# New instruction orders in a fused attention and feed-forward kernel, with the last unit's x2 kept in PSUM and the head's sends rearranged

### What is the reference?

```python
def reference(x, Wq, Wk, Wv, Wg, Wo, lepe_w, lepe_b, kernel, s_in, s_k, bias):
    # x: (32, 256, 128) f32; 8 heads of 16
    x = x + attn(layernorm(x))
    x = x + ffn(layernorm(x))
    return x

def attn(h):
    q, k, v, g = h @ Wq.T, h @ Wk.T, h @ Wv.T, h @ Wg.T      # q, k, v split in heads
    q, k = rope(q), rope(k)
    kv, ksum, vsum = einsum('bshd,bshe->bhde', k, v), k.sum(1), v.sum(1)
    num = einsum('bshd,bhde->bshe', q, kv) * scale + vsum
    den = einsum('bshd,bhd->bsh', q, ksum) * scale + seq_len
    o = num / den + conv5_depthwise(v, lepe_w, lepe_b)
    return (o * g) @ Wo.T

def ffn(h):
    xq = (bf16(h) / s_in).astype(float8_e4m3fn)
    kq = (kernel / s_k).astype(float8_e4m3fn)
    return bf16((xq @ kq) * (s_in * s_k)) + bias
```

### What was edited?

Three things change, and no instruction is added or taken away.

1. A view `x2_end` is laid over the first 128 columns of each tile of the PSUM tensor `p_num`. The last unit's residual writes x2 there and not to SBUF, and the sums (`stats2`), the scaling (`end_norm2`) and the final sum (`end_fin`) of the last unit read it there.
2. SyncE's list begins with the two halves of the first x, the identity and the k table, then the second x, the q table and the columns; before, the identity came first and the tables came between the later loads of x.
3. The orders of the lists of all five engines are new, from the head to the tail (SyncE and three of the lists are shown in part).

```diff
+        x2_end = p_num[:, :, 0:D]
...
-            sp.dma_start(ident[:], ident_c).then_inc(ident_in, 16)
             load_first_x(0)
             load_first_x(1)
+            sp.dma_start(ident[:], ident_c).then_inc(ident_in, 16)
+            sp.dma_start(turn_k_narrow[:], turn_k_c).then_inc(turn_k_in, 16)
             load_x(1)
+            sp.dma_start(turn_q[:], turn_q_c).then_inc(turn_q_in, 16)
+            sp.dma_start(columns[:], columns_c).then_inc(c_in, 16)
+            load_x(2)
+            sp.dma_start(w_o[:], w_o_c).then_inc(w_o_in, 16)
             sp.dma_start(ffn_in[:], ffn_c).then_inc(f_in, 16)
-            load_x(2)
-            sp.dma_start(turn_k_narrow[:], turn_k_c).then_inc(turn_k_in, 16)
             load_x(3)
-            sp.dma_start(turn_q[:], turn_q_c).then_inc(turn_q_in, 16)
             load_x(4)
-            sp.dma_start(columns[:], columns_c).then_inc(c_in, 16)
             load_x(5)
             swap_q(0)
-            sp.dma_start(w_o[:], w_o_c).then_inc(w_o_in, 16)
...
# VectorE, the last unit
-                nc.vector.tensor_tensor(ob[:, LAST % 3, half], x2[:, LAST % 4, half], yc[:, s, half],
+                nc.vector.tensor_tensor(ob[:, LAST % 3, half], x2_end[:, half], yc[:, s, half],
                                         ALU.add).then_inc(end_ob_done[j], 1)
...
-                    last = nc.vector.tensor_scalar(h2[:, LAST % 3, t], x2[:, LAST % 4, t], stats[:, t, 1:2],
+                    last = nc.vector.tensor_scalar(h2[:, LAST % 3, t], x2_end[:, t], stats[:, t, 1:2],
                                                    rs2[:, s, t:t + 1], ALU.subtract, ALU.mult)
...
-                nc.vector.tensor_tensor(x2[:, u % 4, part], p_proj if j is None else p_end_proj[j],
+                nc.vector.tensor_tensor(x2[:, u % 4] if j is None else x2_end[:, part], p_proj if j is None else p_end_proj[j],
                                         xs[:, u % NX, part], ALU.add).then_inc(x2_done, 1)
...
-                    pair = x2[:, u % 4, TPB * b:TPB * (b + 1)].rearrange("p a d -> p d a")
+                    x2_unit = x2[:, u % 4] if j is None else x2_end
+                    pair = x2_unit[:, TPB * b:TPB * (b + 1)].rearrange("p a d -> p d a")
...
# VectorE's order, a part of the middle
             conv_tap(8, 0)
-            turn_q_unit(9)
-            conv_tap(8, 1)
             mask_kv(8)
-            add_lepe(7)
+            conv_tap(8, 1)
+            residual(7)
             conv_tap(8, 2)
-            gate(7)
-            stats1(12)
             turn_k_unit(9)
...
# TensorE's order, a part of the middle
+            attend(7)
+            ffn(5, is_small, (k_turned_done, count(8)))
             transpose_v(8, (tap_done[-1], count(7)))
-            attend(7)
-            project_q(9, (hT_done, count_first(9)))
             project_g(7, (x2_done, count_last(6)))
-            ffn(5, is_small, (k_turned_done, count(8)))
-            key_value(8, (kvs_done, count(7)))
             transpose_t1(7, (t2_done, count_last(6)))
             project_v(9, (yb_done, count(5)))
+            key_value(8, (kvs_done, count(7)))
+            project_o(7, (oT_done, count_last(7)))
+            project_k(9, (v_done, count(9)))
+            project_q(9, (hT_done, count_first(9)))
             sum_v(8, (t1_done, count_last(7)))
...
# TensorE's order, the tail
+            project_o(15, (t2_done, count_last(15, j=0)), j=0)
             ffn(13, is_small, (yb_done, count(12)))
-            project_o(15, (t2_done, count_last(15, j=0)), j=0)
             project_o(15, (tap_done[-1], count(15)), j=1)
             transpose_h2(14, (oT_done, count_last(15, j=0)))
             ffn(14, is_small, (yb_done, count(13)))
             end_transpose_h2(0, (oT_done, count_last(15, j=1)))
+            end_transpose_h2(1, (yb_done, count(14)))
             end_ffn(0, is_small, (t2_done, count_last(15, j=1)))
-            end_transpose_h2(1, (yb_done, count(14)))
             end_ffn(1, is_small, (end_q8_done[0], 1))
```

More of the change, by code:

```diff
@@ L351, in _ @@
             swap_q(7)
+            store(1)
+            load_x(10)
             load_x(11)
-            store(1)
+            turn_h2(5)
+            load_x(12)
             swap_q(8)
-            turn_h2(5)
+            turn_h2(6)
+            load_x(13)
+            swap_q(9)
             store(2)
             store(3)
[L358 to L361, removed]
             store(4)
@@ L568, in _ @@
             conv_middle(4)
             move_y(1)
-            var_eps2(2)
+            norm2(2)
+            move_v(5)
             norm1(7)
-            move_v(5)
-            norm2(2)
             move_hT(6)
-            conv_middle(5)
-            conv_outer(5)
             quantise_if_small(2, is_small)
             var_eps1(8)
+            conv_outer(5)
+            move_y(2)
+            conv_middle(5)
             var_eps2(3)
-            move_y(2)
+            norm1(8)
+            move_v(6)
@@ L581, in _ @@
             norm2(3)
-            move_v(6)
             move_hT(7)
             conv_middle(6)
-            quantise_if_small(3, is_small)
             conv_outer(6)
             var_eps2(4)
+            quantise_if_small(3, is_small)
             move_y(3)
-            norm1(8)
+            norm2(4)
+            var_eps2(5)
             move_v(7)
-            norm2(4)
             var_eps1(9)
             move_hT(8)
+            norm2(5)
+            quantise_if_small(4, is_small)
+            conv_outer(7)
@@ L594, in _ @@
+            move_y(4)
             conv_middle(7)
[L595 to L598, removed]
+            move_v(8)
             norm1(9)
-            move_v(8)
+            quantise_if_small(5, is_small)
+            move_hT(9)
+            move_y(5)
             var_eps1(10)
-            norm2(5)
-            move_hT(9)
+            conv_outer(8)
+            var_eps2(6)
             conv_middle(8)
-            conv_outer(8)
@@ L606, in _ @@
-            quantise_if_small(5, is_small)
-            var_eps2(6)
-            move_y(5)
+            move_v(9)
+            norm2(6)
             norm1(10)
[L610 to L615, removed]
+            round_identity()
             conv_outer(9)
+            conv_middle(9)
             quantise_if_small(6, is_small)
             var_eps2(7)
-            conv_middle(9)
+            move_hT(10)
@@ L622, in _ @@
             move_v(10)
+            var_eps1(12)
+            norm1(11)
+            conv_outer(10)
             move_hT(11)
+            conv_middle(10)
+            quantise_if_small(7, is_small)
+            var_eps1(13)
+            move_y(7)
             norm1(12)
-            quantise_if_small(7, is_small)
-            conv_outer(10)
-            conv_middle(10)
+            move_v(11)
             var_eps2(8)
-            move_y(7)
-            move_v(11)
+            norm1(13)
+            move_hT(12)
             norm2(8)
-            var_eps1(13)
-            move_hT(12)
-            norm1(13)
+            conv_outer(11)
+            conv_middle(11)
+            var_eps2(9)
+            quantise_if_small(8, is_small)
             var_eps1(14)
[L636 to L639, removed]
             move_y(8)
@@ L808, in _ @@
             add_bias(1)
+            pow1(8)
+            final_sum(1)
             pow2(3)
-            pow1(8)
-            add_q(5)
-            final_sum(1)
+            add_bias(2)
             sum_outer(5)
@@ L816, in _ @@
             add_q(6)
-            add_bias(2)
-            add_bias(3)
[L819 to L823, removed]
+            pow2(5)
+            sum_outer(6)
+            add_k(7)
+            pow1(9)
+            final_sum(2)
+            add_bias(3)
+            add_q(7)
             final_sum(3)
-            add_q(7)
             sum_outer(7)
+            add_k(8)
+            pow2(6)
             pow1(10)
-            add_k(8)
+            add_bias(4)
             add_q(8)
-            pow2(6)
-            add_bias(4)
+            sum_outer(8)
+            add_k(9)
+            add_bias(5)
+            pow2(7)
             final_sum(4)
@@ L834, in _ @@
             add_q(9)
-            add_k(9)
-            sum_outer(8)
-            pow2(7)
+            sum_outer(9)
             pow1(12)
-            add_bias(5)
-            sum_outer(9)
+            add_k(10)
             add_bias(6)
-            add_k(10)
             final_sum(5)
+            pow1(13)
+            add_q(10)
             pow2(8)
-            add_q(10)
+            sum_outer(10)
+            add_k(11)
             final_sum(6)
-            pow1(13)
-            add_k(11)
-            sum_outer(10)
             add_q(11)
@@ L852, in _ @@
             pow2(9)
+            pow1(14)
             add_bias(7)
-            pow1(14)
             add_q(12)
-            add_bias(8)
             final_sum(7)
             sum_outer(11)
+            add_bias(8)
+            add_q(13)
+            add_k(13)
             pow2(10)
             pow1(15)
-            add_k(13)
+            sum_outer(12)
```

(228 more changed lines are left out.)

215 lines of the change are left out of this document (95 added, 120 removed).

### What did one profiled run look like?

The page is one execution under the profiler, slowest core; times in us unless marked ns, Lnnn a source line. Parts: engine busy times, 40 slices in busy tenths (PEclk is TensorE's granted clock), DMA queues, the critical chain, the costliest instruction groups (busy, mean ns, idle before and its releaser), DMA issues.

```text
span 164.2 us, 3725 instructions
## 1 busy us (share of the span) xinstructions
PE 152.6 (93%) x1079; PEld 125.1 (76%) x1079; DVE 149.8 (91%) x270; ACT 122.4 (75%) x332; POOL 132.9 (81%) x157
## 2 busy tenths in 40 slices
PE   7999999999999899999989999999999999999620
PEld 2487897988879586988969797988888898886400
DVE  0899999989999898999998899999899999999992
ACT  3369875869989487869879998685998577667831
POOL 1086399898788699989999879899999998789970
PEclk9999999999999999999999999999999999999965
DMA  5933222324211407147262414213211703333413
GB/s 145 300 123 80 68 66 52 78 40 116 50 55 32 134 1 188 41 96 190 38 204 55 145 45 133 66 32 89 77 64 36 191 4 96 74 91 125 165 68 128
DMA packets 16391, 15.52 MB, mean 95 GB/s; under 512 B 8944, under 2 KB 10352, under 8 KB 16368
## 3 DMA queue, kind: packets, MB, share of 16 engines
q1 hardware_dynamic: 15936, 14.99, 32.7%
q10 hardware_dynamic: 432, 0.26, 0.5%
HBM read 5.02 MB, written 4.19 MB: 56 GB/s over the span
## 4 chain that ended last, share of the span: by engine, by line
PE 75%; ACT 6%; POOL 5%; DMA 5%; issue 4%; DVE 3%; ACTq 0%; POOLq 0%; DVEq 0%
PE bank L1427 8%; PE bank L1465 8%; PE bank L1438 8%; PE p_num L1487 8%; PE bank L1418 7%; PE p_num L1479 7%; PE bank L1447 7%; PE bank L1506 6%; DMA h2T<-h 5%; PE bank L1455 4%; PE bank L1496 4%; PE bank L1410 4%; PE bank L1394 3%; ACT h L488 2%; PE bank L1548 2%
## 5 line engine op out<-in xcount | busy, mean ns | idle before, releaser
L1078 DVE SCALAR_TENSOR_TENSOR acc<-bank,columns,acc 128x510 f32<-128x510 f32 (+1 forms) x48 | 35.3, 734 | 0.5 <-ACT outer L456 0.3
L426 ACT ACTIVATE h<-xs,nmr,rs 128x128 f32<-128x128 f32 x60 | 24.6, 485 | 2.3 <-POOL nmr L708 2.3
L488 ACT ACTIVATE h<-x,nmr,rs 128x128 bf16<-128x128 f32 x60 | 24.6, 482 | 1.7 <-POOL nmr L719 1.7
L761 POOL TENSOR_TENSOR acc<-acc,outer 128x508 f32<-128x508 f32 x16 | 20.3, 1269 | 5.1 <-DVE acc L1078 5.1
L705 POOL TENSOR_TENSOR rs<-ve,minus_half 128x4 f32<-128x4 f32 x15 | 15.2, 1012 | 9.3 <-ACT ve L417 9.2
L752 POOL TENSOR_TENSOR k<-k_turned 128x512 f32<-128x512 f32 x16 | 20.4, 1273 | 1.9 <-DVE k_turned L1063 1.9
L745 POOL TENSOR_TENSOR qT<-q_turned,q_swapped 128x512 f32<-128x512 f32 x16 | 20.4, 1276 | 0.5 <-DMA q_swapped<-q_turned 0.5
L1063 DVE TENSOR_TENSOR k_turned<-bank,turn_k 128x1024 f32<-128x1024 f32 x16 | 19.5, 1216 | 1.2 <-PE bank L1427 1.0
L1051 DVE TENSOR_TENSOR q_turned<-bank,turn_q 128x1024 f32<-128x1024 f32 x16 | 19.4, 1214 | 0.1
L716 POOL TENSOR_TENSOR rs<-ve,minus_half 128x4 f32<-128x4 f32 x15 | 15.2, 1016 | 4.6 <-ACT ve L479 4.5
L770 POOL TENSOR_TENSOR yc<-yb,ffn_in 128x512 bf16<-128x512 bf16 x15 | 17.3, 1157 | 0.9 <-ACT yb L520 0.9
(11 more groups left out here) (85 smaller groups left out, 339.8 us busy)
## 6 DMA issues: line engine op xcount, KB each, us to landing
q_swapped<-q_turned SPq DMA_DIRECT2D x32, 128.0 KB, 2.3
xs<-in_x_dram SPq DMA_DIRECT2D x15, 256.0 KB, 3.1
out_dram<-ob SPq DMA_DIRECT2D x15, 256.0 KB, 2.4
xs<-in_x_dram SPq DMA_DIRECT2D x2, 128.0 KB, 3.2
turn_q<-in_turn_q_dram SPq DMA_DIRECT2D x1, 256.0 KB, 4.9
out_dram<-ob SPq DMA_DIRECT2D x2, 128.0 KB, 1.7
h2T<-h SPq DMA_TRANSPOSE x14, 2.4
w_qk<-in_w_qk_dram ACTq DMA_DIRECT2D x1, 128.0 KB, 3.4
```

What stands on the lines that cost most here:

```text
L426: last = nc.scalar.activation(h[:, s, t], xs[:, u % NX, t], ACT.Identity, scale=rs1[:, s, t:t + 1], bias=nmr1[:, s, t:t + 1])
L488: last = nc.scalar.activation(h2[:, s3, t], x2[:, u % 4, t], ACT.Identity, scale=rs2[:, s, t:t + 1], bias=nmr2[:, s, t:t + 1])
L1078: nc.vector.scalar_tensor_tensor(out=part, in0=p_vT[:, :, lo + off:hi + off], scalar=conv_w[:, k:k + 1], in1=part, op0=ALU.mult, op1=ALU.a ...
```

### How long did it take before?

| what | value |
|---|---|
| median of 3 runs | 164.95 us (164.93 to 165.3) |
| the profiled execution, its own time | 166.01 us |
| its span | 164.2 us |
| TensorE (PE) busy, share of the span | 152.6 us, 93% |
| VectorE (DVE) busy | 149.8 us, 91% |
| GpSimd (POOL) busy | 132.9 us, 81% |
| ScalarE (ACT) busy | 122.4 us, 75% |
| DMA | 15.52 MB, mean 95 GB/s |
| mean granted TensorE clock | 0.979 of full speed |

### What was expected?

The prediction took TensorE and VectorE as nearly full between head and tail (29.24 and 28.17 of 30 us), so nothing was counted there. Tail 1.6 and head 0.2 gave 164.95 - 1.6 - 0.2 = 163.1 us, range 161.6 to 164.7.

### Faster or slower?

New time over old: 0.9851, so faster.

| | before | after |
|---|---|---|
| median of 4 runs each | 165.12 us (164.93 to 165.51) | 162.73 us (162.21 to 163.15) |
| ratio, 95% interval | | 0.9851 [0.9829, 0.9874] |
| the profiled execution, its own time | 166.01 us | 163.15 us |
| its span | 164.2 us | 161.4 us |
| second half of the last unit's attention starts on TensorE | 150.03 us | 148.11 us |

The kernel became 1.5% faster, 2.46 us by the ratio. Both profiled executions are a little longer than the medians, the one before by 0.9 us and the one after by 0.4, so the traces' 2.8 us is somewhat too much.

The account below looks back on a forecast made before the run.

Parts of the forecast that it names:

- The scalings wait for GpSimd and stop doing so in PSUM: Tail: with x2 in PSUM the last unit's scalings do not wait for GpSimd; both pairs done near 156.3, 2.8 us earlier.
- The bias addition would still wait and keep back part of the gain: Tail: bias addition, reading SBUF only, waits for GpSimd's last sum at 159.05; without that wait the gain is near 2.7 us.
- The end 1.6 us earlier: Tail: two pairs of bias addition and sum, 0.75 us each, end at 160.55 instead of 162.11, 1.6 us gained.
- Nothing counted for the middle: Body between head and tail: new orders can win only 0.8 to 1.8 us idle per 30 us; nothing counted, about 1 us spread.
- 0.2 us from the head: Head: first x is sent 0.45 us earlier, but first transposes start behind the warm-up products; 0.2 us gain counted.
- the first transposes always stand behind the warm-up products: Head: first transposes start at 6.70, behind the warm-up products and not at the scaling's end at 6.21.

### Why was the prediction right in time and only partly in its steps?

The main cause of the measured 1.5% (165.12 to 162.73 us) is that the last unit's four scalings no longer wait for GpSimd. With x2 of the last unit in PSUM and nothing else changed, the kernel took 0.9911 of the time before, 1.47 us of the 2.46. With the new orders and sends, and x2 left in SBUF, it took 0.9955 of that time, another 0.74 us. The product of the two, 0.9866, lies inside the interval of the measured 0.9851 [0.9829, 0.9874].

- **The scalings wait for GpSimd and stop doing so in PSUM: right.** With x2 in PSUM alone a pair took 0.71 to 0.73 us instead of 1.89 and 2.23, and both were done at 156.41 us, where near 156.3 was predicted. Before, each of the four ended less than 0.1 us behind the end of one GpSimd instruction (155.57, 156.79, 157.91 and 159.13 us beside 155.48, 156.71, 157.82 and 159.05). That GpSimd was what they waited for is shown by a kernel with x2 in SBUF and GpSimd's last additions cut to a few columns: 0.59 and 0.60 us a pair. The Trainium skill, "SBUF — State Buffer", section "SBUF: two separate sides", describes an exclusive lock on the port pair that VectorE and GpSimd share, held for a whole instruction, which a VectorE operation needs in a two-port mode, or with two SBUF inputs against a GpSimd operation that reads SBUF. These durations agree, though no view names the mode of a scaling.
- **The bias addition would still wait and keep back part of the gain: right.** With x2 in PSUM alone it took 1.22 us and ended with GpSimd's last sum; with GpSimd's additions cut away the same instruction took 0.29. It reads two SBUF tensors, and so do GpSimd's additions, which is the second of the two cases of that lock.
- **The end 1.6 us earlier: right in size, with one term left out.** With x2 in PSUM alone the last sum ended 1.73 us earlier (162.11 to 160.38) and the time fell by 1.47 us. The prediction took the last store's own time as unchanged; in the trace the span ended 2.5 us after the last sum instead of 2.1. The two last stores now go out 0.47 us apart instead of 1.43 and are under way together, which is the likely reason; it was not tried apart.
- **Nothing counted for the middle: this step missed.** The middle is the stretch from the first attention to the second half of the last one. The prediction took it as full and gave the new orders no gain, only a spread of 1 us. The new orders and sends together brought 0.74 us, and the new sends at the head alone none, so it is put down to the orders, net of a tail that is 0.5 us longer (14.7 us instead of 14.2; 0.43 of it is a gate product that moved there). The idle time from which it reasoned was the right place to look: TensorE stood idle 0.76 us in 30 us before and 0 after. But it took such gaps as unlikely to close, where they were waits of TensorE for single inputs. The two longest, 0.70 and 0.65 us before, were for fp8 rows (the input of the feed-forward products) whose transposing transfers landed late (4.5 and 3.3 us after their sending, where the median is 2.4). In three more traces with the old orders these two waits made 1.32, 0.81 and 0.66 us together and the middle took 133.99, 133.48 and 133.32 us; in the two traces with the new orders they are gone, and it took 131.97 and 131.89. With the whole change the transfer of the first of them landed in 2.4 us; that of the second was sent 6 us earlier and landed in 4.0 without holding TensorE. That these waits are most of the middle's gain is read from the traces; which of the many moves removed them was not tried. One guess, that sends right behind the two transfers made them late, was tried by moving those sends and fell: the transfers stayed late, and the kernel took 1.007 of the time, as one of the moved loads came too late for VectorE.
- **0.2 us from the head: this step missed.** The new sends alone took 1.0014 [0.9994, 1.0034] of the time, no gain. The first x did come earlier (VectorE's first sums started at 3.09 to 3.17 us in three traces with the new sends, at 3.82 to 4.55 in four with the old), but the prediction followed only this first x. The second and third x, moved behind the tables, came later than VectorE's list asked for them (with the new sends alone it waited 1.19 and 0.49 us for them), and the first attention started at 15.72 to 16.22 us, with the old sends at 15.44 to 16.03. Nor did the first transposes always stand behind the warm-up products, as the prediction read from its one trace: in two others with the old sends they started at 5.66 and 5.70, with the scaling just done.

The sum, 163.1 us predicted and 162.73 measured, owes part of its nearness to luck: the two misses, 0.74 us too little for the middle and 0.2 too much for the head, go opposite ways, and the gain itself was 2.46 us where 1.8 was forecast.

### What carries over to other kernels?

A cheap VectorE instruction that takes three times its usual time and ends together with a GpSimd instruction may be held by it, as here; a kernel with GpSimd's work cut away shows whether it is. If a PSUM bank is free, give the instruction a PSUM operand, and look which of its followers is still held, since the gain ends there. When an input is sent earlier, follow all that is sent later for it, and the list of the engine that takes them: with one load moved back, VectorE waited 2.65 us for it and the kernel lost about 1.2 us. In a middle where two engines are nearly full, look what each small idle time waits for: here two waits of TensorE, 1.35 us together, were gone with new orders, so such waits deserve a term of their own in the sum.

### What was not expected of the hardware?

The head of one and the same list differs between executions by 0.6 us: in four traces whose lists are the same there, the first attention started at 16.03, 15.99, 15.47 and 15.44 us. The thirteen warm-up products at the start, nothing but a row of equal matmuls, took 5.73 us in the profile before and 4.54 in that of the kernel with GpSimd's last additions cut:

```profile
1.18 4.54 PE L1398 MATMUL bank<-zero 128*128 128x512 bf16 x13 [1.18 <-DVE zero L902]
```

In the profile before, all thirteen go about 0.43 us apart, 512 columns at 1.2 a ns, which is the lower of TensorE's two levels (1.2 GHz); in the other, the last five go 0.22 us apart, at the upper one (2.4 GHz). The windows view lists a granted clock of 1.00 for the whole head of both, so only the spacing shows it. But the first x was there earlier too (VectorE's first sums start at 3.82 us instead of 4.41), so how much of the 0.6 us comes from each is not shown. A difference of half a microsecond at the head between two single profiles is therefore no evidence for a change there.
